# A threshold search on VectorE: each round's step taken by one two-column operation that also adds up, and the opening of a tile moved between other passes

## The chip, the cores and the metric

The kernel runs on one core of one Trainium2 chip. The metric is device time in microseconds (us), the lower the better. A core has five engines that run side by side, each in its own order: TensorE (PE, with its weight loads PEld), VectorE (DVE), ScalarE (ACT), GpSimd (POOL) and SyncE (SP, which issues transfers). They wait for one another through semaphores.

## The reference

Two graph layers over x (3327 nodes by 256 features) and an adjacency matrix of 3327 by 3327. The change lies in the first layer, which makes two steps (`s` = 0 and 1). In each step a matrix of logits is made from the current features, and of each of its rows only the largest entries are kept, as many as it takes until their softmax has a mass of 0.9:

```python
logits = Q @ W2 @ K.T / TAU
csum = jnp.cumsum(jax.nn.softmax(vals, axis=1), axis=1)      # vals: a row, sorted downwards
k_i = jnp.sum(csum < P_NUC, axis=1) + 1
masked = jnp.where(keep, logits, -jnp.inf)                   # keep: the k_i largest
A = jax.nn.softmax(masked, axis=1)
Xa = A @ Xa
```

Beside it two row- and column-normalised matrices are applied (`Rf @ Xf`, `Rb @ Xb`), the three results are mixed by small weights and summed, and a layer norm follows. The second layer is a masked attention over all 3327 nodes, after that step 1.

## The kernel before

The kernel does not sort. A tile is 128 rows of the logits (26 tiles, 3327 columns each, 3328 with one more column that is explained below). After the exponentials of a row are in SBUF, the kernel looks for a threshold `mid` by 19 rounds of bisection on a logarithmic scale (`BISECT`): a round passes over the whole row once, adds up what is at most `mid`, and moves `mid` up or down by a factor that `rate(it)` gives (`up` or `down`; the last round has a pair of its own). A last pass, `cut`, sets what is at most the threshold to zero.

The tiles are taken in nine groups `g` of three (`TRIPLES`; the last group, `LAST`, has two). In a group, VectorE searches for the tiles of role 0 and role 1, ScalarE for the tile of role 2, at the same time. Both write their order out by hand:

- VectorE, `for g in range(LAST)` (L860 to L873). `begin(g, r)` (L713) opens a tile with two one-column operations: L715 writes -0.1 Z into the 3328th column of the row, so that the sum in a pass comes out above or below zero (Z is the row's sum), and L716 writes the first `mid`. Then 38 passes, roles 0 and 1 in turn: `evaluate` (L726) is the pass, a SCALAR_TENSOR_TENSOR over 3328 columns that adds up into `mass`; `judge` (L733) turns `mass` into `hit`, `move` (L738) turns `hit` into the new `mid`. `move` of one role stands behind the next pass of the other role, so that it waits for nothing. Between a pass and its `judge` stands what `between(g, b)` has for this beat (`b` = 0 to 37): `take` (L705), which brings 512 columns of the next group's logits out of PSUM, `highest` (L711), which makes the maximum of a row of them, the `cut` of the group before's role 2 (L781), `scale`, and small operations of the other work.
- After the passes come `cut(g, 0)`, `move` of role 1, `cut(g, 1)`, and then the next group's `begin(g + 1, 0)`.
- The last group has one tile for VectorE (`alone`, L748) and one for ScalarE. ScalarE does the first ten rounds of its tile (`FIRST_PART`), VectorE all 19 of its own; then VectorE takes over the other tile (`take_over`, L755) and does the last nine rounds itself (`go_on`, L765 to L770). In these rounds there is no second tile to alternate with: pass, judge and move stand in one chain.
- ScalarE (L674 to L688) needs two passes over 3327 columns a round (L679, L685) and five small operations (L535 to L550) for its tile, and in between (`fill`) it evacuates transposed blocks (L558) and makes the exponentials of the next group's tiles (L523).
- TensorE makes the logits, transposes the cut rows (L972), multiplies them (L983) and sweeps the two normalised matrices (L939) in each beat's idle time.

GpSimd has little to do in this layer: in step 0 small copies (L500), in step 1 transfers that add into DRAM.

## Time and profile before

| | |
|---|---|
| time, median of 3 runs | 3704.87 us (3702.70 to 3707.47) |
| profiled execution, its own time | 3701.07 us |
| its span | 3699.3 us |
| VectorE busy | 3446.8 us, 93% of the span |
| ScalarE busy | 3145.3 us, 85% |
| TensorE busy | 2920.7 us, 79% |
| GpSimd busy | 408.9 us, 11% |
| the 608 passes of L726 | 2236.9 us, 3679 ns each |
| the 646 one-column moves, L738 | 101.9 us, 158 ns each |
| the 646 one-column judgements, L733 | 96.9 us, 150 ns each |
| search of step 0, of step 1 | about 70 to 1549 us, about 1594 to 3064 us |

How to read it: busy is the sum of the durations in the records, where the end of one instruction can overlap the start of the next, so two short operations cost an engine less than their durations say. What an operation costs is read from the starts of the instructions around it. The share of an engine over the whole span is a mean over phases with different limits; what matters here is what happens inside the two searches.

### The profile page before, as it was taken

What the parts mean: (1) busy time and instruction counts of PE and PEld (TensorE: products, weight loads), DVE (VectorE), ACT (ScalarE), POOL (GpSimd) and SP (SyncE); (2) the same over time, 40 slices, a digit from 0 to 9 for tenths busy, and PEclk for the clock granted to TensorE, in tenths of its full rate; (3) what the DMA queues carried; (4) which work ended last, traced back from release to release, by engine and by line L of the source; (5) the groups of instructions that cost most, each with busy time, mean ns of one, the idle gap of its engine ahead of it and who ended that gap; (6) DMA issues with size and microseconds to landing.
All of it is one profiled execution on the core that took longest, in us unless ns stands there. A gap on an engine that the chain in (4) does not pass through costs nothing. (4 is left out here: it accounts for less than half of the span.)

```text
span 3699.3 us, 42354 instructions
## 1 busy us (share of the span) xinstructions
PE 2920.7 (79%) x14004; PEld 2065.5 (56%) x14004; DVE 3446.8 (93%) x4688; ACT 3145.3 (85%) x4587; POOL 408.9 (11%) x457
## 2 busy tenths in 40 slices
PE   6578787887878787638879797888879744799998
PEld 4466666675757566413536354444536434577887
DVE  7999999999999999699999999999999994577887
ACT  6999999999999999489999999999999972354443
POOL 3000000000000000000000000000000003244444
PEclk9779898898989898769989898989999877999999
DMA  2112121312222220072121121212121104355563
GB/s 94 65 57 89 62 93 64 101 55 86 68 77 91 68 89 14 32 209 61 38 47 39 42 55 36 49 36 49 37 54 38 33 5 128 99 161 187 197 215 102
DMA packets 157021, 288.52 MB, mean 78 GB/s; under 512 B 14081, under 2 KB 93377, under 8 KB 153409
## 3 DMA queue, kind: packets, MB, share of 16 engines
q1 hardware_dynamic: 120400, 205.97, 17.8%
q10 hardware_dynamic: 21744, 62.79, 4.9%
q0 software_dynamic: 14656, 17.04, 3.3%
q8 instruction: 111, 1.82, 0.2%
q14 instruction: 110, 0.89, 0.1%
HBM read 232.80 MB, written 59.77 MB: 79 GB/s over the span
## 5 line engine op out<-in xcount | busy, mean ns | idle before, releaser
L726 DVE SCALAR_TENSOR_TENSOR s_dump<-s_rows,s_mid 128x3328 bf16<-128x3328 f32 x608 | 2236.9, 3679 | 2.1 <-issue 0.8
L679 ACT ACTIVATE s_adump<-s_rows,s_mid 128x3327 int8<-128x3327 f32 x324 | 995.1, 3071 | 10.5
L685 ACT ACTIVATE s_adump<-s_rows,s_mid 128x3327 int8<-128x3327 f32 x324 | 991.0, 3059 | 0.0
L939 PE MATMUL bank<-x,s_slab 128*128 128x512 f32 x1352 | 626.8, 607 | 0.0
L983 PE MATMUL bank<-hb,s_wT 128*128 128x256 f32 x1352 | 351.3, 404 | 118.0 <-ACT s_wT L558 117.9
L939 PEld LDWEIGHTS bank<-x,s_slab 128*128 128x128 f32 x1352 | 263.6, 196 | 276.5 <-issue 264.5
L983 PE MATMUL bank<-xab,s_wT 128*128 128x256 f32 x1352 | 349.7, 403 | 72.1 <-ACT s_wT L558 72.1
L939 PE MATMUL bank<-hb,s_slab 128*128 128x257 f32 x1352 | 361.7, 409 | 0.0
L916 PE MATMUL bank<-kh,qs 128*128 128x512 f16 (+1 forms) x364 | 144.2, 396 | 272.2 <-DVE s_rows L705 262.3
L972 PE MATMUL bank<-ident,s_rows 128*128 128x128 f32 x1352 | 227.5, 295 | 158.4 <-DVE s_rows L781 157.4
L983 PEld LDWEIGHTS bank<-hb,s_wT 128*128 128x128 f32 x1352 | 254.6, 199 | 171.3 <-ACT s_wT L558 84.9
L983 PEld LDWEIGHTS bank<-xab,s_wT 128*128 128x128 f32 x1352 | 258.6, 202 | 116.5 <-issue 42.7
L939 PEld LDWEIGHTS bank<-hb,s_slab 128*128 128x128 f32 x1352 | 276.8, 208 | 61.6 <-issue 16.9
L972 PEld LDWEIGHTS bank<-ident,s_rows 128*128 128x128 f32 x1352 | 185.1, 155 | 223.4 <-DVE s_rows L781 165.7
L558 ACT ACTIVATE s_wT<-bank 128x512 f32<-128x512 f32 (+1 forms) x364 | 199.4, 550 | 94.4 <-PE bank L972 94.2
L1421 ACT ACTIVATE e_wh<-bank 128x512 f16<-128x512 f32 (+1 forms) x182 | 101.3, 565 | 201.9 <-PE bank L1553 201.5
L705 DVE TENSOR_SCALAR_CACHE_REDUCE s_rows<-bank 128x512 f32<-128x512 f32 (+1 forms) x364 | 233.8, 647 | 11.7 <-PE bank L917 10.3
L916 PEld LDWEIGHTS bank<-kh,qs 128*128 128x128 f16 x364 | 44.3, 122 | 354.9 <-DVE s_rows L705 320.2
L500 POOL COPY qs<-s_q 64x128 f16<-64x128 f16 x26 | 53.5, 2058 | 1468.2 <-ACT s_q L624 1468.2
L1370 POOL TENSOR_TENSOR e_rows<-e_rows,e_adj 128x3328 f32<-128x3328 f32 x25 | 181.2, 7248 | 233.7 <-ACT e_rows L1382 233.7
L944 PEld LDWEIGHTS bank<-hb,strip 128*128 128x128 f32 x1352 | 192.6, 200 | 13.9
L781 DVE SCALAR_TENSOR_TENSOR s_rows<-s_rows,s_mid 128x3328 f32<-128x3328 f32 x52 | 191.4, 3681 | 0.7
(183 smaller groups left out, 4740.4 us busy)
## 6 DMA issues: line engine op xcount, KB each, us to landing
s_slab<-adjT_dram SPq DMA_DIRECT2D x104, 448.0 KB, 3.9
s_slab<-adjT_dram SPq DMA_DIRECT2D x104, 384.0 KB, 3.6
e_adj<-adjR_dram ACTq DMA_DIRECT2D x23, 1664.0 KB, 7.2
strip<-adjR_dram SPq DMA_DIRECT2D x52, 448.0 KB, 3.5
strip<-adjR_dram SPq DMA_DIRECT2D x52, 384.0 KB, 3.3
e_ring<-sc_d SPq DMA_DIRECT2D x72, 256.0 KB, 5.7
sc_d<-e_stage SPq DMA_DIRECT2D x60, 256.0 KB, 2.4
su_d<-s_su_out ACTq DMA_DIRECT2D x26, 256.0 KB, 2.0
```

The lines of the kernel that those rows point to most:

```text
L558: nc.scalar.activation(wT[:, n % 2, 0:w], bank_of("quad", n)[:, 0:w], ACT.Copy).then_inc(S["ev_done"], 1)
L679: nc.scalar.activation(adump[:], row(g, r), ACT.Sign, bias=st(mid, g, 2), accum_out=cnt[:]).then_inc(S["a_eval"], 1)
L685: nc.scalar.activation(adump[:], row(g, r), ACT.Relu, bias=st(mid, g, 2), accum_out=gap[:]).then_inc(S["a_eval"], 1)
L705: nc.vector.tensor_scalar(rows[:, home(g, r), ch * CH:ch * CH + w], psL[n % 2][:, 0:w], 1.0, None, ALU.mult, ALU.max, accum_out=mx[:, home ...
L726: nc.vector.scalar_tensor_tensor(out=dump[:], in0=wide_row(g, r), scalar=st(mid, g, r), in1=wide_row(g, r), op0=ALU.is_le, op1=ALU.mult, a ...
L781: nc.vector.scalar_tensor_tensor(out=wide_row(g, r), in0=wide_row(g, r), scalar=st(mid, g, r), in1=wide_row(g, r), op0=ALU.is_gt, op1=ALU. ...
L916: nc.tensor.matmul(psL[n % 2][:, 0:w], lhs, kh2[:, cols], start=True, stop=False)
L939: ins = nc.tensor.matmul(acc, slab[:, i % NSLAB, j - PIECES[p], :], s_op[:, j, 0:SN], start=False, stop=(j == NT - 1))
L944: ins = nc.tensor.matmul(psS[t % 2][:, SN + j:SN + j + 1], strip[:, i % 2, k * P:(k + 1) * P], s_op[:, 0, D:SN], start=False, stop=(j == N ...
L972: ins = nc.tensor.transpose(bank[:, k * P:(k + 1) * P], rows[:, home(g, r), j * P:(j + 1) * P], ident[:])
L983: ins = nc.tensor.matmul(psA[f % 2][:, 0:D], wT[:, n % 2, k * P:(k + 1) * P], a_op[:, j, 0:D], start=(j == 0), stop=(j == NT - 1))
L1370: nc.gpsimd.tensor_tensor(em[:, t % 3], em[:, t % 3], adj[:, t % 3], ALU.mult).then_inc(S["w_ready"], 1)
```

## The change

It does three things, in both steps.

1. **A round's step.** `judge` and `move` go. In their place stand `scale_sides`, a TENSOR_TENSOR of two columns that makes `(up - down) * mid` and `down * mid` (the two factors come from a table `rates` of [128, 19, 2]), and `settle`, a SCALAR_TENSOR_TENSOR of two columns. Its first operand is `sure`, whose column 0 is the pass's sum and whose column 1 is the constant -1; each is compared with zero, multiplied with the sides, and the two products are added up straight into `mid`. `scale_sides` needs only the old `mid` and stands right behind the pass, `settle` stands where `judge` stood and waits for the pass and for `scale_sides`. The `move` of the other role behind a pass is gone. An accumulating operation is recorded with a second one, DVE_READ_ACCUMULATOR, as the passes are.
2. **Openings.** `begin(g, 1)` stands behind the first pass of role 0 instead of behind that pass's judgement, and `begin(g + 1, 0)` between `cut(g, 0)` and `cut(g, 1)` (for the last group it stays behind `cut(g, 1)`).
3. **Constants.** The table and the two -1 columns are filled by 40 one-column MEMSETs on GpSimd, at the start of each step; VectorE waits for all of them once, before its first `begin`.

The sizes of the passes, the cuts, the takes and all work of ScalarE and TensorE are what they were; seven one-column tiles of ScalarE now lie side by side in one tile `little`.

```diff
+        little = sb(tag + "little", [P, 7], F32)
+        cnt, gap, base, over, sgn, fac, mean = (little[:, k:k + 1] for k in range(7))
+        trio = sb(tag + "trio", [P, 3, 2, 2], F32)
+        sure, sides_of, moves = ([trio[:, k, r] for r in range(2)] for k in range(3))
+        rates = sb(tag + "rates", [P, BISECT, 2], F32)
...
+            for r in range(2):
+                nc.gpsimd.memset(sure[r][:, 1:2], -1.0).then_inc(S["rates_ready"], 1)
+            for it in range(BISECT):
+                up, down = rate(it)
+                nc.gpsimd.memset(rates[:, it, 0:1], up - down).then_inc(S["rates_ready"], 1)
+                nc.gpsimd.memset(rates[:, it, 1:2], down).then_inc(S["rates_ready"], 1)
...
-                                               op0=ALU.is_le, op1=ALU.mult, accum_out=st(mass, g, r)).then_inc(mass_done[r], 1)
-
-            def judge(g, it, r):
-                n = BISECT * g + it
-                up, down = rate(it)
-                dve.wait_ge(mass_done[r], n + 1)
-                nc.vector.tensor_scalar(st(hit, g, r), st(mass, g, r), 0.0, up - down, ALU.is_le, ALU.mult).then_inc(hit_ready[r], 1)
-
-            def move(g, it, r):
-                n = BISECT * g + it
-                dve.wait_ge(hit_ready[r], n + 1)
-                nc.vector.scalar_tensor_tensor(out=st(mid, g, r), in0=st(hit, g, r), scalar=rate(it)[1], in1=st(mid, g, r),
-                                               op0=ALU.add, op1=ALU.mult).then_inc(mid_ready[r], 1)
+                                               op0=ALU.is_le, op1=ALU.mult, accum_out=sure[r][:, 0:1]).then_inc(mass_done[r], 1)
+
+            def scale_sides(g, it, r):
+                nc.vector.tensor_tensor(sides_of[r], rates[:, it], st(mid, g, r).to_broadcast([P, 2]), ALU.mult).then_inc(sides_ready[r], 1)
+
+            def settle(g, r, n):
+                dve.wait_ge(mass_done[r], n)
+                dve.wait_ge(sides_ready[r], n)
+                nc.vector.scalar_tensor_tensor(out=moves[r], in0=sure[r], scalar=0.0, in1=sides_of[r], op0=ALU.is_le, op1=ALU.mult,
+                                               accum_out=st(mid, g, r)).then_inc(mid_ready[r], 1)
...
-                judge(LAST, it, 0)
-                move(LAST, it, 0)
+                scale_sides(LAST, it, 0)
+                settle(LAST, 0, n + 1)
...
+            dve.wait_ge(S["rates_ready"], 2 * BISECT + 2)
+            begin(0, 0)
             for g in range(LAST):
-                begin(g, 0)
                 for it in range(BISECT):
                     for r in range(2):
-                        if it == 0 and r == 1:
+                        evaluate(g, it, r)
+                        if it == 0 and r == 0:
                             begin(g, 1)
-                        evaluate(g, it, r)
-                        if it + r >= 1:
-                            move(g, it + r - 1, 1 - r)
+                        scale_sides(g, it, r)
                         between(g, 2 * it + r)
-                        judge(g, it, r)
+                        settle(g, r, BISECT * g + it + 1)
                 cut(g, 0)
-                move(g, BISECT - 1, 1)
+                if g + 1 < LAST:
+                    begin(g + 1, 0)
                 cut(g, 1)
```

`go_on` is changed in the same way as `alone`. In the changed program the lines are shifted: the pass is L736, `scale_sides` L740, `settle` L745, `begin` L725 and L726, `take` L715, `cut` L784, the pass of `alone` L755. The tile names in the rows below are the program's: `s_mass`, `s_hit`, `s_mid` the small columns, `s_trio` the new tile that holds `sure`, the sides and the products.

First place: VectorE in step 0, group 0, a round with nothing between pass and judgement, and one that has a take in it. Before:

```order
L738 SCALAR_TENSOR_TENSOR s_mid<-s_hit,s_mid 128x1 [waits s0_hit1]
L733 TENSOR_SCALAR s_hit<-s_mass 128x1 [waits s0_mass0]
L726 SCALAR_TENSOR_TENSOR s_dump,s_mass<-s_rows,s_mid 128x3328 [waits s0_mass0,s0_mid1]
L738 SCALAR_TENSOR_TENSOR s_mid<-s_hit,s_mid 128x1 [waits s0_hit0]
L705 TENSOR_SCALAR s_rows,s_mx<-bank 128x512 [waits s0_lg_done]
L733 TENSOR_SCALAR s_hit<-s_mass 128x1 [waits s0_mass1]
L726 SCALAR_TENSOR_TENSOR s_dump,s_mass<-s_rows,s_mid 128x3328 [waits s0_mass1,s0_mid0]
```

And with the change:

```order
L740 TENSOR_TENSOR s_trio<-s_rates,s_mid 128x2
L745 SCALAR_TENSOR_TENSOR s_trio,s_mid<-s_trio 128x2 [waits s0_sides0,s0_mass0]
L736 SCALAR_TENSOR_TENSOR s_dump,s_trio<-s_rows,s_mid 128x3328 [waits s0_mass0,s0_mid1]
L740 TENSOR_TENSOR s_trio<-s_rates,s_mid 128x2
L715 TENSOR_SCALAR s_rows,s_mx<-bank 128x512 [waits s0_lg_done]
L745 SCALAR_TENSOR_TENSOR s_trio,s_mid<-s_trio 128x2 [waits s0_sides1,s0_mass1]
L736 SCALAR_TENSOR_TENSOR s_dump,s_trio<-s_rows,s_mid 128x3328 [waits s0_mass1,s0_mid0]
```

The one-column move behind a pass has become the two-column scaling of the same role, which waits for nothing, and the judgement ahead of the next pass has become the step itself, which waits for two things.

Second place: VectorE at the end of group 0 and the opening of group 1 (`s0_exp_done` is the exponentials of the tile that is opened). Before:

```order
L733 TENSOR_SCALAR s_hit<-s_mass 128x1 [waits s0_mass1]
L781 SCALAR_TENSOR_TENSOR s_rows,s_kept<-s_rows,s_mid 128x3328 [waits s0_mid0]
L738 SCALAR_TENSOR_TENSOR s_mid<-s_hit,s_mid 128x1 [waits s0_hit1]
L781 SCALAR_TENSOR_TENSOR s_rows,s_kept<-s_rows,s_mid 128x3328 [waits s0_mid1]
L715 TENSOR_SCALAR s_rows<-s_Z 128x1 [waits s0_exp_done]
L716 TENSOR_SCALAR s_mid<-s_Z 128x1
L726 SCALAR_TENSOR_TENSOR s_dump,s_mass<-s_rows,s_mid 128x3328 [waits s0_mass1,s0_begun0]
L733 TENSOR_SCALAR s_hit<-s_mass 128x1 [waits s0_mass0]
L715 TENSOR_SCALAR s_rows<-s_Z 128x1 [waits s0_exp_done]
L716 TENSOR_SCALAR s_mid<-s_Z 128x1
L726 SCALAR_TENSOR_TENSOR s_dump,s_mass<-s_rows,s_mid 128x3328 [waits s0_mass0,s0_begun1]
```

And with the change:

```order
L740 TENSOR_TENSOR s_trio<-s_rates,s_mid 128x2
L745 SCALAR_TENSOR_TENSOR s_trio,s_mid<-s_trio 128x2 [waits s0_sides1,s0_mass1]
L784 SCALAR_TENSOR_TENSOR s_rows,s_kept<-s_rows,s_mid 128x3328 [waits s0_mid0]
L725 TENSOR_SCALAR s_rows<-s_Z 128x1 [waits s0_exp_done]
L726 TENSOR_SCALAR s_mid<-s_Z 128x1
L784 SCALAR_TENSOR_TENSOR s_rows,s_kept<-s_rows,s_mid 128x3328 [waits s0_mid1]
L736 SCALAR_TENSOR_TENSOR s_dump,s_trio<-s_rows,s_mid 128x3328 [waits s0_mass1,s0_begun0]
L725 TENSOR_SCALAR s_rows<-s_Z 128x1 [waits s0_exp_done]
L726 TENSOR_SCALAR s_mid<-s_Z 128x1
L740 TENSOR_TENSOR s_trio<-s_rates,s_mid 128x2
L745 SCALAR_TENSOR_TENSOR s_trio,s_mid<-s_trio 128x2 [waits s0_sides0,s0_mass0]
```

The two opening operations of role 0 went from behind the second cut to ahead of it, and those of role 1 from behind the judgement to ahead of the step.

Third place: VectorE in step 0, the last group, its tile opened and searched alone. Before:

```order
L715 TENSOR_SCALAR s_rows<-s_Z 128x1 [waits s0_exp_done]
L716 TENSOR_SCALAR s_mid<-s_Z 128x1
L748 SCALAR_TENSOR_TENSOR s_dump,s_mass<-s_rows,s_mid 128x3328 [waits s0_mass1,s0_begun0]
L733 TENSOR_SCALAR s_hit<-s_mass 128x1 [waits s0_mass0]
L738 SCALAR_TENSOR_TENSOR s_mid<-s_hit,s_mid 128x1 [waits s0_hit0]
L748 SCALAR_TENSOR_TENSOR s_dump,s_mass<-s_rows,s_mid 128x3328 [waits s0_mid0]
```

And with the change:

```order
L725 TENSOR_SCALAR s_rows<-s_Z 128x1 [waits s0_exp_done]
L726 TENSOR_SCALAR s_mid<-s_Z 128x1
L755 SCALAR_TENSOR_TENSOR s_dump,s_trio<-s_rows,s_mid 128x3328 [waits s0_mass1,s0_begun0]
L740 TENSOR_TENSOR s_trio<-s_rates,s_mid 128x2
L745 SCALAR_TENSOR_TENSOR s_trio,s_mid<-s_trio 128x2 [waits s0_sides0,s0_mass0]
L755 SCALAR_TENSOR_TENSOR s_dump,s_trio<-s_rows,s_mid 128x3328 [waits s0_mid0]
```

The chain pass, judge, move, pass has become pass, step, pass, with the scaling beside it.

## Rows read from the trace of the kernel before

**Rows 1.** Busy time by stretch: the two searches up to the hand-over; us (instructions) per engine.
```profile
core 0: us, PE busy (x) PEld busy (x) DVE busy (x) ACT busy (x) POOL busy (x), PEclk, DMA share, GB/s
70.00:1505.00 1435.00, 1108.90 (x5456) 887.38 (x5455) 1426.64 (x1811) 1419.81 (x2066) 49.32 (x22) 0.87 0.22 72
1594.00:3023.00 1429.00, 1131.31 (x3704) 646.12 (x3705) 1418.04 (x1757) 1391.78 (x1930) 67.70 (x77) 0.90 0.22 50
```
**Rows 2.** Waits of ScalarE from 1650 to 2960 us: total, times, longest.
```profile
ACT s_wT L558 <- PE bank L972: 18.8, 20, 3.0
```
**Rows 3.** Timeline of the hand-over in both steps: start, duration, engine, line.
```profile
1501.33 0.16 DVE L789 RECIPROCAL s_rk<-s_kept 128x1 f32<-128x1 f32 x1
1505.29 0.15 DVE L755 TENSOR_SCALAR s_rows<-s_Z 128x1 f32<-128x1 f32 x1 [3.80 <-ACT s_mid L550]
...
3022.50 0.39 ACT L550 ACTIVATE s_mid<-s_sgn,s_mean,s_fac 128x1 f32<-128x1 f32 x1
3022.70 0.16 DVE L789 RECIPROCAL s_rk<-s_kept 128x1 f32<-128x1 f32 x1
3022.92 0.15 DVE L755 TENSOR_SCALAR s_rows<-s_Z 128x1 f32<-128x1 f32 x1
```
**Rows 4.** Timeline of VectorE, a plain round of step 0.
```profile
429.51 3.69 DVE L726 SCALAR_TENSOR_TENSOR s_dump<-s_rows,s_mid 128x3328 bf16<-128x3328 f32 x1
433.12 0.08 DVE L726 DVE_READ_ACCUMULATOR s_dump<-s_rows,s_mid 128x1 f32 x1
433.12 0.15 DVE L738 SCALAR_TENSOR_TENSOR s_mid<-s_hit,s_mid 128x1 f32<-128x1 f32 x1
433.24 0.15 DVE L733 TENSOR_SCALAR s_hit<-s_mass 128x1 f32<-128x1 f32 x1
433.32 3.69 DVE L726 SCALAR_TENSOR_TENSOR s_dump<-s_rows,s_mid 128x3328 bf16<-128x3328 f32 x1
```
**Rows 5.** Timeline of VectorE, a round with a take.
```profile
109.34 3.68 DVE L726 SCALAR_TENSOR_TENSOR s_dump<-s_rows,s_mid 128x3328 bf16<-128x3328 f32 x1
...
113.01 0.68 DVE L705 TENSOR_SCALAR_CACHE_REDUCE s_rows<-bank 128x512 f32<-128x512 f32 x1
...
113.62 0.15 DVE L733 TENSOR_SCALAR s_hit<-s_mass 128x1 f32<-128x1 f32 x1
113.69 3.67 DVE L726 SCALAR_TENSOR_TENSOR s_dump<-s_rows,s_mid 128x3328 bf16<-128x3328 f32 x1
```
**Rows 6.** Timeline of VectorE, the end of a group in step 1.
```profile
2929.54 3.68 DVE L781 SCALAR_TENSOR_TENSOR s_rows<-s_rows,s_mid 128x3328 f32<-128x3328 f32 x1
...
2933.34 3.68 DVE L781 SCALAR_TENSOR_TENSOR s_rows<-s_rows,s_mid 128x3328 f32<-128x3328 f32 x1
...
2937.20 3.69 DVE L748 SCALAR_TENSOR_TENSOR s_dump<-s_rows,s_mid 128x3328 bf16<-128x3328 f32 x1
```
**Rows 7.** Timeline of VectorE, a round of the last group, alone.
```profile
1419.30 3.69 DVE L748 SCALAR_TENSOR_TENSOR s_dump<-s_rows,s_mid 128x3328 bf16<-128x3328 f32 x1
...
1423.03 0.15 DVE L733 TENSOR_SCALAR s_hit<-s_mass 128x1 f32<-128x1 f32 x1
1423.21 0.16 DVE L738 SCALAR_TENSOR_TENSOR s_mid<-s_hit,s_mid 128x1 f32<-128x1 f32 x1
1423.41 3.69 DVE L748 SCALAR_TENSOR_TENSOR s_dump<-s_rows,s_mid 128x3328 bf16<-128x3328 f32 x1
```
**Rows 8.** Timeline of VectorE in the second layer: 512 columns with no accumulator.
```profile
3301.12 0.68 DVE L1514 TENSOR_TENSOR e_wl<-bank,e_wh 128x512 f16<-128x512 f32 x1
3301.72 0.68 DVE L1454 TENSOR_TENSOR e_rows<-bank,e_pen 128x512 f32<-128x512 f32 x1
```
**Rows 9.** One line: VectorE's openings, 16 groups and both last ones.
```profile
L715 DVE TENSOR_SCALAR s_rows<-s_Z x34: 142/145/151, 70.2 to 2937.0; 128x1 f32<-128x1 f32 x34
```
**Rows 10.** Timeline of GpSimd: two small MEMSETs in a row.
```profile
3092.64 0.12 POOL L1153 MEMSET m_mv<- 128x32 f32 x1 [10.53 <-POOLq L95]
3092.70 0.10 POOL L1154 MEMSET m_power<- 128x4 f32 x1
```

More of the change, by code:

```diff
@@ L391, in layer_step @@
         mx = sb(tag + "mx", [P, 6, NCH], F32)
-        nb, Z, target, mid, hit, mass, kept, rk = (
-            sb(tag + n, [P, 6], F32) for n in ("nb", "Z", "target", "mid", "hit", "mass", "kept", "rk"))
-        cnt, gap, base, over, sgn, fac, mean = (sb(tag + n, [P, 1], F32) for n in ("cnt", "gap", "base", "over", "sgn", "fac", "mean"))
+        nb, Z, target, mid, kept, rk = (
+            sb(tag + n, [P, 6], F32) for n in ("nb", "Z", "target", "mid", "kept", "rk"))
+        little = sb(tag + "little", [P, 7], F32)
[3 more added lines that the diff above has]
+        rates = sb(tag + "rates", [P, BISECT, 2], F32)
         u12 = sb(tag + "u12", [P, KC, 2 * D], F32)
@@ L423, in layer_step @@
         mass_done = [sem(f"{tag}mass{r}") for r in range(2)]
-        begun, mid_ready, hit_ready = ([sem(f"{tag}{n}{r}") for r in range(2)] for n in ("begun", "mid", "hit"))
+        begun, mid_ready, sides_ready = ([sem(f"{tag}{n}{r}") for r in range(2)] for n in ("begun", "mid", "sides"))
         def st(t, g, r):
@@ L541, in above @@
                 act.wait_ge(S["a_eval"], 2 * n + 1)
[L542 removed]
+                nc.scalar.activation(over, cnt, ACT.Identity, scale=st(mid, g, 2), bias=base).then_inc(S["a_over"], 1)
             def settle(g, n):
@@ L684, in _ @@
                     act.wait_ge(S["a_eval"], 2 * n + 1)
-                    nc.scalar.activation(adump[:], row(g, r), ACT.Relu, bias=st(mid, g, 2), accum_out=gap[:]).then_inc(S["a_eval"], 1)
+                    nc.scalar.activation(adump[:], row(g, r), ACT.Relu, bias=st(mid, g, 2), accum_out=gap).then_inc(S["a_eval"], 1)
                     for b in beats(g, 2 * it + 1):
```

27 lines of the change are left out of this document (11 added, 16 removed).

## The prediction

> **What bounds the kernel now.** I read the busy time by stretch first. In both searches, up to the point where VectorE takes over ScalarE's last tile, VectorE is busy 1426.6 of 1435 us and 1418.0 of 1429 us, ScalarE 1419.8 and 1391.8 [rows 1]. Two engines are full, so the question is which of them ends last. They search different tiles and meet at the hand-over, where VectorE needs the `mid` that ScalarE has reached after its ten rounds. The timeline there is the view that decides the case [rows 3]. In step 0 VectorE issued its last reciprocal at 1501.33 and then sat for 3.80 us until ScalarE's `mid` came. In step 1 the reciprocal stands at 3022.70; the next operation could follow 0.07 us later, as short ones do, but stands at 3022.92, just after ScalarE's `mid` (3022.50, 0.39 long): VectorE waited about 0.15 us. So up to the hand-over ScalarE's chain is the longer one, by 3.8 us in step 0 and by 0.15 us in step 1. Two things follow. Whatever VectorE gains before the hand-over gives nothing, since ScalarE's operations are not changed. And whatever it loses there is hidden for 3.8 us in step 0 and hardly at all in step 1. Behind the hand-over VectorE runs its last nine rounds and the last cut alone, and all that it gains or loses counts.
>
> **A plain round.** Before [rows 4]: the pass starts at 429.51; 3.61 us later the read of its accumulator and the other tile's move start together; the judgement waits for the read and starts 0.12 us after it; the next pass starts at 433.32. That is 3.81 us. Of the two small operations only little is seen: the move hides in the 0.12 us that the sum needs to arrive, and the next pass starts 0.20 us after the move. So the 308 ns of the two durations aren't what can be saved.
>
> With the change the scaling starts where the move did, at 3.61. The trace has no two-column TENSOR_TENSOR; the nearest row is the one-column move, 0.15 us long, with a result that a dependent pass used 0.20 us after its start [rows 4, 7]. I take 0.20. The step waits for it and starts at 3.81, not at 3.73, where the sum is there. This is the new wait: the scaling is late, not the pass. Queued behind the step is the next pass.
>
> What the step itself costs its engine is the unknown. A short operation lets the next start 0.07 us later: take to judgement to pass, 113.62 to 113.69 [rows 5]. A step is two records, the operation and the read of its accumulator (0.08 us long). The rows on what a read costs: a take of 512 columns with a read lets the next start after 0.61 us [rows 5], 512 columns without one after 0.60 us [rows 8]. So a read costs about 0.01 us behind a long operation, and I take 0.08 us for the step with its read. From above, the read could take its own slot behind so short an operation: 0.07 us as a short operation, 0.08 us by its duration. From below, the step costs no more than the judgement did, 0.07.
>
> The plain round is then 3.81 + 0.08 = 3.89 us against 3.81: **+0.077 us** (3.608 + 0.197 + 0.08 - 3.808 with one more digit, an estimate from averages over neighbouring rounds). I count plain rounds in the order of VectorE's instructions: 114 ahead of the hand-over in step 0 (91 with nothing or one tiny operation between pass and step, 23 with the maximum `highest`, which is too short to cover the scaling) and 118 in step 1 (95 and 23). That is 8.8 and 9.1 us.
>
> **A covered round.** Where a take, a cut, three reciprocals or a low part stand between, the scaling ends behind them. Before, such a round is 0.07 for the move, 0.61 for the take and 0.07 for the judgement [rows 5]; after, 0.07 for the scaling and 0.08 for the step: +0.014 us. 182 of them in step 0, 178 in step 1: 2.5 us each. The 8 first rounds of role 0 in each step have two opening operations in the same gap as before, and stay at zero.
>
> **Ends of groups.** Before [rows 6]: first cut to second 3.80 us, because the move that it needs stands between; second cut to the next pass 3.86, because the opening's `mid` is used at once. A cut by itself lets the next operation start after 3.61, as a pass does [rows 4]. After: the openings' two operations, 0.07 each, stand between the cuts, 3.745; and the pass follows the second cut after 3.61. Saved: 0.055 + 0.25 = 0.305 us at seven ends of groups, 0.055 at the eighth, where the opening stays behind the cut: **-2.2 us** in each step.
>
> **The last group.** Before [rows 7]: 4.11 us a round, of which 0.50 us are the chain behind the pass. After, the step starts at 3.81, its read at 3.89, and what needs a read starts 0.12 us behind it [rows 4]: 4.00 to 4.01. Saved **0.105 us** a round: 19 rounds ahead of the hand-over, -2.0 us, and nine behind it, -0.95 us, in each step.
>
> **The constants.** Forty MEMSETs of 0.06 us (one to the next [rows 10]) are 2.4 us on GpSimd, begun when the step's block begins, together with VectorE's 21 takes of some 15 us; the first opening stands at 70.2 us in step 0 [rows 9]. The takes hide them. If each cost 0.4 us, VectorE would begin late. In step 1 they stand ahead of GpSimd's transfers into DRAM in its queue, whose sums are read only behind the search, 1400 us later. Zero.
>
> **The sum.** Ahead of the hand-over, step 0: 8.8 + 2.5 - 2.2 - 2.0 = +7.1 us, of which ScalarE's lateness hides 3.8: +3.3. Step 1: 9.1 + 2.5 - 2.2 - 2.0 = +7.4, less 0.15: +7.2. Behind: twice -0.95. In all 3.3 + 7.2 - 1.9 = **+8.6 us**. I round to +8. ScalarE would be delayed a little itself, since the cuts and the maxima come up to some us later, but then it isn't the last. Against the profiled execution of 3701.1 us that is 3709; this execution lies 3.8 us under the median of the runs, 3704.9, so the time to be measured is **3713 us**. A measurement of this kernel tells about 0.2%, 7.4 us, from no change; the forecast lies just beyond it.
>
> **A rule to weigh.** The rows say that the read is nearly free (0.60 against 0.61 us [rows 5, 8]). The Trainium skill, in "VectorE: DVE Perf Modes", section "Rules for kernel authors", holds that fusing chained operations gains nothing and that the number of operations is what to lower; its section "Two Vector instructions with no wait between them" counts an operation that writes its accumulator out as two. By these, a round goes from two small operations to three, and the change costs a slot in every round; by the rows it costs 0.01 us. Nothing else here hangs on this rule, and the first rival below, which it favours, is priced from rows.
>
> **The rivals.**
> *The read takes a slot of its own.* For it: no row of this kernel shows a read behind a short operation; all stand behind at least 255 columns, where it could hide. Against: a read and the operation behind it start at the same moment in every row [rows 4]. Price: 0.065 to 0.083 us in each of the 608 rounds and 56 lone ones, with nothing left to hide it: +43 to +55 on top of 8, so 3756 to 3768 us. If only part of the slot shows, it lies between, from 3713 up.
> *It does not get slower.* The mechanism: the scaling's result is there when the sum is (0.12 us behind the read instead of 0.20), and the step then costs what the judgement did. For it: the rows have no scaling, and 0.20 us is that of another operation. Then rounds cost the same as before, VectorE has 4.2 us less to do ahead of each hand-over, ScalarE ends last there, and only the nine rounds behind count: -1.9 us, 3703 us. The point from which it decides: each 0.01 us off a plain round's 0.077 takes 2.3 us off the whole, so from 0.07 us downwards the loss is within 0.2%.
> *Faster.* The same, and besides ScalarE's 18.8 us of waits for TensorE's transposes in step 1 [rows 2] shrink by half, as the cuts come earlier: 3694 us. Against: the cuts would come earlier by tenths of a us within a group, and the waits are 20 of 0.94 us in the mean.
> *The change doesn't do what it says:* excluded for the order, which shows it.
>
> **Chances.** The forecast's mechanism 0.55, with a range of its own of 3708 to 3718 us; the read's slot 0.22, half of it below 3756; no slower 0.15; faster 0.04; the rest, a mishap such as late constants, 0.04. The range of 8 in 10 reaches from the third case to the lower price of the second: 3702 to 3756. Of the forecast, a good third lies within 0.2% and the rest beyond. With the third case that makes 0.37 for no change that can be told, 0.58 for slower, 0.05 for faster.
>
> **What would show it.** In the profile after: plain rounds of 3.88 to 3.89 us, with the step 0.19 to 0.20 us behind the scaling's start; rounds with a take of 4.36 to 4.37; lone rounds of 4.00; 3.61 from the second cut to the next pass; VectorE's wait at the hand-over gone in both steps, and ScalarE instead done some 3 and 7 us before it. ScalarE's and TensorE's operations keep their durations. I am wrong if the step's read pushes the next pass (a plain round of 3.95 or more), if a plain round stays at 3.81, or if VectorE still waits at L755's counterpart in step 1.

## The result and the profile after

The changed kernel takes 3748.49 us, the median of four runs (3747.52 to 3750.11), against 3705.94 us of the kernel before, run beside it (3702.70 to 3707.47): a ratio of 1.0117, with a 95% interval of 1.0105 to 1.0130. It is 1.2% slower, 43 us. The prediction had said slower, with 3713 us and a range up to 3756. The measured time lies inside that range, but far outside the 3708 to 3718 us that the prediction gave its own mechanism. The late scaling that it named is in the trace; the whole loss is five times the +8.6 us that it made of it.

The profiled execution has a span of 3746.6 us, 47.3 more than before. A plain round of VectorE shows why. Its timeline after; the columns are start, duration, engine, line, operation. Before, they are in [rows 4].

```profile
95.57 3.69 DVE L736 SCALAR_TENSOR_TENSOR s_dump<-s_rows,s_mid 128x3328 bf16<-128x3328 f32 x1
99.18 0.08 DVE L736 DVE_READ_ACCUMULATOR s_dump<-s_rows,s_mid 128x1 f32 x1
99.18 0.16 DVE L740 TENSOR_TENSOR s_trio<-s_rates,s_mid 128x2 f32<-128x2 f32 x1
99.45 0.16 DVE L745 SCALAR_TENSOR_TENSOR s_trio<-s_trio 128x2 f32<-128x2 f32 x1
...
99.59 3.69 DVE L736 SCALAR_TENSOR_TENSOR s_dump<-s_rows,s_mid 128x3328 bf16<-128x3328 f32 x1
```

The scaling (L740) starts 3.61 us behind the pass, as forecast. The step (L745) starts 0.27 us behind the scaling, not 0.20, and the next pass 0.14 us behind the step, not 0.08. So the round is 4.02 us where 3.89 were forecast and 3.81 are in [rows 4].

A round with a take, to be read against [rows 5]:

```profile
111.99 3.68 DVE L736 SCALAR_TENSOR_TENSOR s_dump<-s_rows,s_mid 128x3328 bf16<-128x3328 f32 x1
...
115.67 0.68 DVE L715 TENSOR_SCALAR_CACHE_REDUCE s_rows<-bank 128x512 f32<-128x512 f32 x1
...
116.28 0.16 DVE L745 SCALAR_TENSOR_TENSOR s_trio<-s_trio 128x2 f32<-128x2 f32 x1
...
116.36 3.68 DVE L736 SCALAR_TENSOR_TENSOR s_dump<-s_rows,s_mid 128x3328 bf16<-128x3328 f32 x1
```

Here the step stands behind the take and finds both results there; the pass follows 0.08 us later. The round is 4.37 us, 0.02 more than before, as forecast. The end of a group, against [rows 6]:

```profile
2975.77 0.16 DVE L745 SCALAR_TENSOR_TENSOR s_trio<-s_trio 128x2 f32<-128x2 f32 x1
...
2975.86 3.68 DVE L784 SCALAR_TENSOR_TENSOR s_rows<-s_rows,s_mid 128x3328 f32<-128x3328 f32 x1
...
2979.46 3.68 DVE L784 SCALAR_TENSOR_TENSOR s_rows<-s_rows,s_mid 128x3328 f32<-128x3328 f32 x1
...
2983.31 3.68 DVE L755 SCALAR_TENSOR_TENSOR s_dump<-s_rows,s_mid 128x3328 bf16<-128x3328 f32 x1
```

Cut follows cut after 3.60 us where there were 3.80 (at the seven other ends, with an opening between them, 3.73 to 3.74 us; 3.745 were forecast). The cut starts 0.09 us behind the step, while a pass starts 0.14 behind it. The cut waits for one semaphore, the pass for two: this difference was the first lead. (In the pass's code the wait for its own `mid` is written first and the wait for the other tile's pass last. The order lists of the change print the wait that is written last in front.)

The hand-over in both steps, against [rows 3]:

```profile
1528.70 0.16 DVE L792 RECIPROCAL s_rk<-s_kept 128x1 f32<-128x1 f32 x1
1529.83 0.15 DVE L762 TENSOR_SCALAR s_rows<-s_Z 128x1 f32<-128x1 f32 x1 [0.97 <-ACT s_mid L560]
...
3066.06 0.39 ACT L560 ACTIVATE s_mid<-s_little 128x1 f32<-128x1 f32 x1
...
3068.57 0.16 DVE L792 RECIPROCAL s_rk<-s_kept 128x1 f32<-128x1 f32 x1
3068.65 0.13 DVE L762 TENSOR_SCALAR s_rows<-s_Z 128x1 f32<-128x1 f32 x1
```

Before, VectorE waited 3.80 us for ScalarE in step 0. Now it still waits 0.97 us, although its own work up to there has grown by 26.5 us (first opening to last reciprocal: 71.08 to 1528.70, before 70.22 to 1501.33, and the row starts 0.9 us later because its takes do). In step 1 ScalarE's `mid` comes at 3066.06 and VectorE 2.6 us later. So ScalarE has slowed down almost as much as VectorE, though not one of its operations became longer. Busy time by stretch, up to the hand-over, against [rows 1]:

```profile
core 0: us, PE busy (x) PEld busy (x) DVE busy (x) ACT busy (x) POOL busy (x), PEclk, DMA share, GB/s
70.00:1529.00 1459.00, 1102.22 (x5458) 887.86 (x5458) 1441.77 (x2137) 1421.58 (x2064) 25.32 (x22) 0.87 0.22 71
1620.00:3068.00 1448.00, 1138.14 (x3703) 645.16 (x3702) 1431.26 (x2076) 1392.58 (x1930) 67.57 (x77) 0.90 0.21 49
```

ScalarE is busy 1421.6 us as before (1419.8), in a stretch that is 24 us longer. What it waits for, in step 0, first before and then after (total us, times, longest):

```profile
ACT s_wT L558 <- PE bank L972: 1.5, 3, 1.0
```

```profile
ACT s_wT L568 <- PE bank L976: 13.5, 10, 4.2
ACT s_su_out L611 <- PE bank L1007: 8.6, 7, 1.8
```

It waits for TensorE's transposes and products. TensorE in turn waits for VectorE to take its logits out of PSUM, and for the rows that VectorE cuts and TensorE transposes, before and after (100 to 1480 us):

```profile
PE bank L916 <- DVE s_rows L705: 113.2, 46, 27.6
PE bank L972 <- DVE s_rows L781: 42.5, 8, 7.2
```

```profile
PE bank L920 <- DVE s_rows L715: 191.6, 58, 29.4
PE bank L976 <- DVE s_rows L784: 69.1, 8, 12.9
```

This is the likely way: VectorE's takes and cuts come later, TensorE's logits, transposes and what is queued behind them come later, and ScalarE waits for TensorE. TensorE's waits for ScalarE's copies of the transposes fell at the same time, from 117.9 to 69.1 us. That ScalarE is held back by VectorE is shown by e10 below, whose edit touches VectorE's judgement alone: VectorE's own work up to the hand-over of step 0 grew by 13.5 us, and ScalarE's search by 10.7. By which of the two waits the delay is passed on, no run separates. The two searches aren't a race of two independent engines.

Where the 47.3 us lie: 23.7 between first opening and hand-over of step 0, 19.5 in step 1, 0.9 ahead of the first opening, and 3.3 behind the two hand-overs.

### The profile page after: what moved, and what is told of

Its sections match the earlier page's. It is cut to its first block and busy times, and to the rows that moved or that the text cites. A ratio compares the mean times of both kernels' runs of the same rounds, so it can differ in the third digit from the quotient of the medians.

```text
span 3746.6 us, 43766 instructions
## 1 busy us (share of the span) xinstructions
PE 2922.8 (78%) x14004; PEld 2067.3 (55%) x14004; DVE 3474.3 (93%) x5352; ACT 3148.0 (84%) x4587; POOL 386.8 (10%) x537
## 5 line engine op out<-in xcount | busy, mean ns | idle before, releaser
L736 DVE SCALAR_TENSOR_TENSOR s_dump<-s_rows,s_mid 128x3328 bf16<-128x3328 f32 x608 | 2238.5, 3682 | 1.2 <-issue 1.0
L943 PE MATMUL bank<-hb,s_slab 128*128 128x257 f32 x1352 | 352.3, 401 | 0.0
L715 DVE TENSOR_SCALAR_CACHE_REDUCE s_rows<-bank 128x512 f32<-128x512 f32 (+1 forms) x364 | 233.6, 646 | 4.8 <-PE bank L921 3.2
L784 DVE SCALAR_TENSOR_TENSOR s_rows<-s_rows,s_mid 128x3328 f32<-128x3328 f32 x52 | 191.1, 3678 | 0.1
L510 POOL COPY qs<-s_q 64x128 f16<-64x128 f16 x26 | 29.8, 1148 | 1513.1 <-ACT s_q L634 1513.1
```

Of the source, the lines that this page charges most:

```text
L715: nc.vector.tensor_scalar(rows[:, home(g, r), ch * CH:ch * CH + w], psL[n % 2][:, 0:w], 1.0, None, ALU.mult, ALU.max, accum_out=mx[:, home ...
L736: nc.vector.scalar_tensor_tensor(out=dump[:], in0=wide_row(g, r), scalar=st(mid, g, r), in1=wide_row(g, r), op0=ALU.is_le, op1=ALU.mult, a ...
L784: nc.vector.scalar_tensor_tensor(out=wide_row(g, r), in0=wide_row(g, r), scalar=st(mid, g, r), in1=wide_row(g, r), op0=ALU.is_gt, op1=ALU. ...
L943: ins = nc.tensor.matmul(acc, slab[:, i % NSLAB, j - PIECES[p], :], s_op[:, j, 0:SN], start=False, stop=(j == NT - 1))
```

## The experiments

Twelve kernels were run. The table has the mean distance from one pass of VectorE to the next, from the timeline, for rounds with nothing between pass and step (88 and 87 of them in the two steps), with a take of 512 columns (112, step 0), and in the last group, where the rounds run alone (18 or 19, step 0, ahead of the hand-over and behind it); and the median time of the runs.

| kernel | plain, step 0 / 1 | with take | alone | time, us |
|---|---|---|---|---|
| before | 3.805 / 3.816 | 4.357 | 4.107 | 3705.94 |
| changed | 4.029 / 4.023 | 4.380 | 4.080 | 3748.49 |
| e1 one wait ahead of the step | 3.889 / 3.887 | 4.379 | 4.008 | 3713.67 |
| e2 one wait ahead of the pass | 3.971 / 3.971 | 4.380 | 4.123 | 3735.27 |
| e3 both | 3.888 / 3.883 | 4.378 | 4.009 | 3712.71 |
| e4 step's waits swapped | 3.951 / 3.949 | 4.381 | 4.011 | 3723.48 |
| e12 e2 and e4 together | 3.898 / 3.900 | 4.378 | 4.048 | 3712.90 |
| e5 e3, scaling a pass earlier | 3.810 / 3.809 | 4.377 | 4.009 | 3704.81 |
| e9 before, extra wait written second | 3.808 / 3.808 | 4.357 | 4.111 | 3702.92 |
| e10 before, extra wait written first | 3.909 / 3.909 | 4.361 | 4.164 | 3722.29 |
| e6 before, openings moved | 3.804 / 3.816 | 4.361 | 4.109 | 3706.92 |
| e7 combination | 3.796 / 3.796 | 4.362 | 4.004 | 3703.48 |
| e8 combination, nine rounds | 3.797 / 3.796 | 4.362 | 4.004 | 3700.53 |
| e11 new rounds, old openings | 4.029 / 4.024 | 4.381 | 4.085 | 3750.66 |

The kernel before was at 3704.4 to 3704.9 us in the runs beside the experiments. Rounds alone vary by up to 0.04 us between the two steps of one kernel (e2: 4.123 and 4.082), plain ones by 0.01.

### e1: one wait ahead of the step

```diff
-                nc.vector.tensor_tensor(sides_of[r], rates[:, it], st(mid, g, r).to_broadcast([P, 2]), ALU.mult).then_inc(sides_ready[r], 1)
+                nc.vector.tensor_tensor(sides_of[r], rates[:, it], st(mid, g, r).to_broadcast([P, 2]), ALU.mult).then_inc(mass_done[r], 1)
...
-                dve.wait_ge(mass_done[r], n)
-                dve.wait_ge(sides_ready[r], n)
+                dve.wait_ge(mass_done[r], 2 * n)
```

> The changed kernel, but the scaling and the pass count up the same semaphore and the step waits for it once, instead of for two semaphores. Theory A (a second wait costs a place in the engine's queue of about 0.05 us wherever the engine has just been held): the step stands 0.20 us behind the scaling instead of 0.27, a plain round takes about 3.95 us instead of 4.02 to 4.03, a lone round 4.01 instead of 4.08; 232 plain and 56 lone rounds, so 15 to 20 us less than the changed kernel's 3748. Theory B (a dependent operation simply has to stand 0.27 us behind this TENSOR_TENSOR): the round stays at 4.02, the time at 3748.

Measured: 3713.67 us, ratio 1.0023 (1.0013 to 1.0034) to the kernel before. Timeline of a plain round:

```profile
94.38 3.68 DVE L736 SCALAR_TENSOR_TENSOR s_dump<-s_rows,s_mid 128x3328 bf16<-128x3328 f32 x1
...
97.98 0.15 DVE L740 TENSOR_TENSOR s_trio<-s_rates,s_mid 128x2 f32<-128x2 f32 x1
98.17 0.16 DVE L744 SCALAR_TENSOR_TENSOR s_trio<-s_trio 128x2 f32<-128x2 f32 x1
...
98.26 3.68 DVE L736 SCALAR_TENSOR_TENSOR s_dump<-s_rows,s_mid 128x3328 bf16<-128x3328 f32 x1
```

The step stands 0.19 us behind the scaling, and the pass 0.09 behind the step: 3.88 us, the forecast of a plain round to the hundredth. Theory B falls: the dependency itself takes 0.19, where 0.20 was taken from the move in [rows 4, 7]. The gain is 35 us, about twice what theory A had, because the pass's 0.055 us went too, although the pass still has its two waits here. The expectation had missed that.

### e2, e3: no double wait ahead of the pass, and both

```diff
-if n + r >= 1:
-    dve.wait_ge(mass_done[1 - r], n + r)
```

> The changed kernel without the pass's wait for the other tile's pass, which the step ahead of it has waited for already; the pass keeps its wait for its own mid. Theory A (each wait is a place in the queue, and shows where the engine has no lead): the pass stands 0.09 us behind the step instead of 0.14, as the cut does, which has one wait; a plain round takes 3.97 to 3.98 us; about 12 us less than 3748. Theory B (the 0.14 us are the step's read, which takes a slot of its own): no change, 4.02 and 3748.

> The changed kernel with both of the above: one wait ahead of the step, one ahead of the pass. Theory A: scaling at 3.61 us, step at 3.81, next pass at 3.90: plain rounds of 3.89 to 3.90, the 3.89 that was forecast; 232 of them at 0.13 us less make 30 us, so about 3718 us, 10 to 15 above the kernel before. Theory B: 4.02 and 3748. If the two savings don't add up, one wait hides behind the other: 3.93 to 3.98 and 3725 to 3740 us.

Measured: e2 3735.27 us, ratio 1.0080 (1.0060 to 1.0100); e3 3712.71 us, ratio 1.0020 (1.0010 to 1.0030). The timeline of e2:

```profile
98.73 0.15 DVE L738 TENSOR_TENSOR s_trio<-s_rates,s_mid 128x2 f32<-128x2 f32 x1
99.00 0.16 DVE L743 SCALAR_TENSOR_TENSOR s_trio<-s_trio 128x2 f32<-128x2 f32 x1
...
99.09 3.68 DVE L734 SCALAR_TENSOR_TENSOR s_dump<-s_rows,s_mid 128x3328 bf16<-128x3328 f32 x1
```

The pass now stands 0.09 us behind the step, the step still 0.27 behind the scaling. So the 0.14 us weren't the read. Theory A holds for e2, with 13 us saved, and for e3's rounds. But e3 is no better than e1. In these kernels the pass's second wait shows only where the step ahead of it has a second wait too; e9 below shows that this alone is not enough.

### e4, e12: the order of the step's two waits

```diff
-dve.wait_ge(mass_done[r], n)
 dve.wait_ge(sides_ready[r], n)
+dve.wait_ge(mass_done[r], n)
```

> The changed kernel with the step's two waits in the other order: first the one for the scaling, then the one for the pass. Both are over when the scaling's result is there, about 0.20 us behind its start. Theory A (a place in the queue for the second wait, whichever it is): the step still stands 0.25 to 0.27 us behind the scaling, rounds of 4.00 to 4.03. A rival (only the wait that ends last counts if it stands first in the queue, since the other is then passed at once): 0.20 us behind the scaling, 3.95.

> The changed kernel with two edits: the step's waits in the order scaling, pass, and the pass without its wait for the other tile's pass. The step keeps two semaphores. Theory A (a second wait costs 0.07 us only where it stands ahead and is the one held, and the next instruction's second wait shows 0.055 us only behind such a double wait): step 0.20 us behind the scaling, pass 0.085 us behind the step, plain rounds of 3.89, 3713 us, the same as with one semaphore for both. Rival (the merged semaphore itself was what saved time): 3.95 and 3723 us, as with the order alone.

Measured: e4 3723.48 us in one run; e12 3712.90 us, ratio 1.0023 (1.0011 to 1.0034). Timeline of e4:

```profile
98.29 0.15 DVE L740 TENSOR_TENSOR s_trio<-s_rates,s_mid 128x2 f32<-128x2 f32 x1
98.49 0.16 DVE L745 SCALAR_TENSOR_TENSOR s_trio<-s_trio 128x2 f32<-128x2 f32 x1
...
98.63 3.69 DVE L736 SCALAR_TENSOR_TENSOR s_dump<-s_rows,s_mid 128x3328 bf16<-128x3328 f32 x1
```

The order of two lines is worth 25 us, by one run of e4. With the wait for the scaling written first, the step stands 0.20 us behind it; theory A as I had it, a price for any second wait, is wrong for the step, and the rival is right. The pass keeps its 0.14 us. e12 drops the pass's second wait as well and comes to 3.90 us and e3's time, with two semaphores still in the step: what counts is not how many there are but which one stands alone. (e12's profiled execution was an outlier, 3720.79 us against 3712.3 to 3713.8 in its seven others; its rounds are from that one.)

### e9, e10: the same two orders in the kernel before

This is the test of the rule on a kernel that has no scaling and no read in its step. In e9 the added wait stands behind the one for the pass; in e10 the same line stands ahead of it.

```diff
                 dve.wait_ge(mass_done[r], n + 1)
+                dve.wait_ge(begun[r], 2 * (g + 1))
```

> The kernel before, whose judgement waits for a second semaphore besides its pass, one that has long been reached (the tile's opening), written behind the wait for the pass. In the changed kernel the step's two waits cost 0.07 us in the order pass, scaling and nothing in the order scaling, pass. Theory A (of two waits, the one written last is passed ahead of the instruction in a queue place of its own, and costs 0.07 us only if it is itself the one that is held): here the held one, for the pass, is written first, so the judgement stays 0.12 us behind the read; the double wait of the next pass may now show, 0.05 us: plain rounds of 3.81 to 3.86, 3704 to 3716 us. Theory B (any second wait costs 0.07 us): 3.88, and 3720 us. Theory C (a wait that is already reached costs nothing): 3.81 and 3705.

> The same as the run before, with the two waits of the judgement in the other order: the one for the opening, long reached, first, the one for the pass, which is held, last. Theory A: the judgement starts 0.19 us behind the pass's read instead of 0.12, a plain round takes 3.88 to 3.93 us: +16 to +28 us on 232 rounds, 3720 to 3733 us. Theory B: 3.88, 3720, as the other order. Theory C: 3.81 and 3705.

Measured: e9 3702.92 us, ratio 0.9995 (0.9985 to 1.0006); e10 3722.29 us, ratio 1.0047 (1.0031 to 1.0063). Timelines of e9 and of e10, from the end of a pass:

```profile
430.31 0.15 DVE L739 SCALAR_TENSOR_TENSOR s_mid<-s_hit,s_mid 128x1 f32<-128x1 f32 x1
430.43 0.15 DVE L734 TENSOR_SCALAR s_hit<-s_mass 128x1 f32<-128x1 f32 x1
430.51 3.69 DVE L726 SCALAR_TENSOR_TENSOR s_dump<-s_rows,s_mid 128x3328 bf16<-128x3328 f32 x1
```

```profile
433.73 0.15 DVE L739 SCALAR_TENSOR_TENSOR s_mid<-s_hit,s_mid 128x1 f32<-128x1 f32 x1
433.92 0.15 DVE L734 TENSOR_SCALAR s_hit<-s_mass 128x1 f32<-128x1 f32 x1
434.02 3.68 DVE L726 SCALAR_TENSOR_TENSOR s_dump<-s_rows,s_mid 128x3328 bf16<-128x3328 f32 x1
```

In e9 nothing changes. In e10 the judgement stands 0.19 us behind the read instead of 0.12 and the pass 0.10 behind the judgement instead of 0.08: a round of 3.91 us. The wait that was added is the same, and it is long reached in both. So it is the order that counts.

The trace shows why. The wait that is written last is a record of its own on VectorE's sequencer, an EVENT_SEMAPHORE at the line of that wait. One line's records by count, duration in ns, and first and last start; the step's wait for the scaling in the changed kernel, then the judgement's last wait in e9 and in e10:

```profile
L744 DVEq EVENT_SEMAPHORE  x664: 21/21/21, 75.3 to 3105.4; - x166
```

```profile
L733 DVEq EVENT_SEMAPHORE  x646: 21/21/21, 71.1 to 3017.2; - x162
```

```profile
L733 DVEq EVENT_SEMAPHORE  x646: 21/21/21, 74.6 to 3038.7; - x162
```

In e9 the first of them is passed when the first pass has just started (71.09 us); in e10 it is held until that pass's sum is there (its read starts at 74.44). Where these records stand in a plain round, in us behind the start of the scaling (of the `move` in the kernel before, e9 and e10), the median of the 175 plain rounds of both steps (in e9 of the 161 whose record is passed during the pass):

| kernel | step's own record passed | step or judgement | pass's own record passed | next pass |
|---|---|---|---|---|
| before | none | 0.118 | 0.132 | 0.198 |
| e9 | 3.5 earlier | 0.118 | 0.132 | 0.197 |
| e10 | 0.121 | 0.189 | 0.228 | 0.294 |
| changed | 0.195 | 0.268 | 0.341 | 0.407 |
| e1 | none | 0.190 | 0.206 | 0.276 |
| e2 | 0.194 | 0.267 | none | 0.353 |
| e4 | 0.120 | 0.193 | 0.266 | 0.332 |
| e12 | 0.123 | 0.196 | none | 0.281 |

Two things can be read from it. First, the separate record is passed at the moment at which a single wait would have released the instruction (0.12 for the sum, 0.19 for the scaling), and the instruction follows 0.07 us later. If the wait held longest is in this record, the 0.07 us are lost (changed kernel, e2, e10). If it is the shorter one, they lie inside the longer wait (e4, e12), and if it has long been reached, they are gone by before the instruction's turn (e9). Second, the pass's record. It stands 0.015 us behind the step or judgement where that has no record of its own or passed it long ago, 0.07 behind it in the changed kernel and e4, and 0.04 in e10; the pass follows 0.066 to 0.07 us behind its record in all. So the pass's second wait costs its 0.055 us not because two neighbours have two waits each, as in e9 too, but where the step's record was passed only just before the step.

The Trainium skill, in "Perfetto Trace Analysis", section "Identifying Dependency Chains", says that an instruction that waits on several engines may have semaphore instructions with its further wait conditions put in ahead of it. The trace agrees, with 664 such records for 664 steps, although both semaphores are counted up by VectorE itself. The Trainium skill's "VectorE: DVE Perf Modes", section "The DRAIN you can't avoid", holds that a semaphore behind each operation costs nothing extra. That was measured with one semaphore to an operation; with two, e9 agrees, and in e10 the same pair costs 18 us, so here the measurement decides.

### e5: the scaling a pass earlier

In the groups, `scale_sides` of one role stands behind the other role's pass, on top of e3, and waits for its `mid` itself:

```diff
...
-scale_sides(g, it, r)
+    scale_sides(g, 0, 0)
+if r == 0:
+    scale_sides(g, it, 1)
+elif it + 1 < BISECT:
+    scale_sides(g, it + 1, 0)
```

> As the kernel with one wait each ahead of step and pass, and the scaling moved out of the chain: in the groups it stands behind the other tile's pass, where the kernel before had its move, so its result is there a whole pass earlier. Theory A (what is left of the loss, 3.89 against 3.81 us in a plain round, is the scaling's result coming at 3.81 instead of the sum's at 3.73): the step starts 0.12 us behind the pass's read, the next pass 0.09 us later, a plain round takes 3.82; 232 of them give back 15 to 18 us of VectorE's time; then ScalarE ends last at the hand-overs again, and the whole is 3700 to 3705 us, level with the kernel before. Rival (the step's start is set by the sum's read and two operands of two columns, not by the scaling): the round stays at 3.89 and the time at 3713.

Measured: 3704.81 us, ratio 0.9999 (0.9990 to 1.0008).

```profile
93.97 3.68 DVE L734 SCALAR_TENSOR_TENSOR s_dump<-s_rows,s_mid 128x3328 bf16<-128x3328 f32 x1
...
97.57 0.15 DVE L742 TENSOR_TENSOR s_trio<-s_rates,s_mid 128x2 f32<-128x2 f32 x1
97.69 0.16 DVE L749 SCALAR_TENSOR_TENSOR s_trio<-s_trio 128x2 f32<-128x2 f32 x1
...
97.77 3.68 DVE L734 SCALAR_TENSOR_TENSOR s_dump<-s_rows,s_mid 128x3328 bf16<-128x3328 f32 x1
```

The step stands 0.12 us behind the pass's read, and a plain round is 3.80 us. The rival falls: the rest of the loss was the late scaling. With this the new rounds are level with the old ones, and no better: in e7 below, with one wait each, the old ones take 3.796 us, 0.014 less.

### e6: the openings alone

```diff
+begin(0, 0)
 for g in range(LAST):
-    begin(g, 0)
...
     move(g, BISECT - 1, 1)
+    if g + 1 < LAST:
+        begin(g + 1, 0)
     cut(g, 1)
```

> The kernel before with only the openings moved: begin of role 1 behind the first pass, begin of the next group's role 0 behind the first cut and the move, ahead of the second cut. VectorE has about 0.3 us less to do at each of seven ends of groups, 2 us a step. Theory A (ScalarE's mid comes last at both hand-overs, so VectorE's gain becomes a longer wait there): 3704 to 3705 us, within 0.05% of the kernel before, VectorE's wait at the hand-over of step 0 up from 3.8 to about 6 us. Rival B (both engines move together, since ScalarE waits for rows that VectorE cuts and for maxima that it makes, so what VectorE gains reaches ScalarE too): 3700 to 3701 us, and the wait stays near 3.8.

Measured: 3706.92 us, ratio 1.0003 (0.9994 to 1.0012). The hand-over of step 0:

```profile
1500.91 0.16 DVE L789 RECIPROCAL s_rk<-s_kept 128x1 f32<-128x1 f32 x1
1507.12 0.15 DVE L755 TENSOR_SCALAR s_rows<-s_Z 128x1 f32<-128x1 f32 x1 [6.05 <-ACT s_mid L550]
```

VectorE is at its last reciprocal only 0.4 us earlier than before, ScalarE's `mid` comes 1.8 us later, and the wait is 6.05 us. The whole gains nothing, as theory A says; that ScalarE comes later although VectorE doesn't is not explained. In step 1 the gain went elsewhere. VectorE's waits for TensorE's logits in that search, before and with the openings moved:

```profile
DVE s_rows L705 <- PE bank L917: 6.9, 7, 2.2
```

```profile
DVE s_rows L705 <- PE bank L919: 12.1, 9, 3.0
```

The ends of groups in this search are 0.25 us shorter and their first rounds 0.19, 3.2 us together; the waits ahead of the takes grew by 5.2 us. I hadn't foreseen this one: a faster VectorE runs into TensorE.

### e7, e8: the best parts together

The kernel before's `judge` and `move` in the groups, the openings moved, no double wait ahead of the pass, and the new step with one wait only in the rounds alone; e8 also gives ScalarE nine rounds of its last tile in step 0 (`PARTS = (9, 10)` in place of `FIRST_PART = 10`).

```diff
-                settle(g, r, BISECT * g + it + 1)
+                judge(g, it, r)
...
-                scale_sides(LAST, it, 0)
-                settle(LAST, 0, n + 1)
+                step(it, 0, BISECT * LAST + 2 * (it + 1))
```

> A combination: the kernel before's judge and move in the groups of two tiles, the openings moved, no double wait ahead of a pass, and the new step with one wait only in the rounds that run alone (19 ahead of the hand-over and nine behind it). Alone rounds 4.01 instead of 4.11. Theory A (ScalarE last at the hand-over): only the rounds behind it count, 2 times 9 times 0.10 = 1.9 us: 3702 to 3703 us, with VectorE's wait at step 0's hand-over near 8 us. Rival B (ScalarE follows VectorE): about 4 us more, 3698.

> The combination before, and ScalarE does nine instead of ten rounds of its last tile in step 0, VectorE ten instead of nine. ScalarE's round there takes 8.2 us, VectorE's 4.0. Theory A: ScalarE's mid comes 8.2 us earlier, which takes VectorE's wait of about 8 us to nearly nothing, and VectorE has 4.0 us more to do: 4 us less than the combination with ten rounds, 3698 to 3699 us, which would be faster than both kernels. Rival B (the wait was not 8 but about 4 us): no difference, 0 to 0.5 us.

Measured: e7 3703.48 us, ratio 0.9996 (0.9987 to 1.0005); e8 3700.53 us, ratio 0.9986 (0.9978 to 0.9995). The hand-over of step 0, first in e7, then in e8 (with ScalarE's `mid`):

```profile
1499.63 0.17 DVE L802 RECIPROCAL s_rk<-s_kept 128x1 f32<-128x1 f32 x1
1505.72 0.15 DVE L773 TENSOR_SCALAR s_rows<-s_Z 128x1 f32<-128x1 f32 x1 [5.93 <-ACT s_mid L562]
```

```profile
1496.19 0.39 ACT L562 ACTIVATE s_mid<-s_little 128x1 f32<-128x1 f32 x1
...
1499.36 0.16 DVE L802 RECIPROCAL s_rk<-s_kept 128x1 f32<-128x1 f32 x1
1499.44 0.14 DVE L773 TENSOR_SCALAR s_rows<-s_Z 128x1 f32<-128x1 f32 x1
```

A round alone takes 4.00 us instead of 4.11. In e7 that mostly lengthens the wait, to 5.93 us (8 were expected). In e8 ScalarE is 2.9 us early, VectorE goes straight on, and the hand-over is 6.3 us earlier, for one round of 4.0 us more behind it. That leaves 2.3; the medians differ by 3.0. e8 beats both kernels, by 0.14% over the kernel before: within the bound of 0.2%, though its interval leaves out 1.

### e11: the new rounds with the old openings

> The changed kernel with the openings where the kernel before had them: begin of role 0 behind both cuts, begin of role 1 ahead of its first pass; the new rounds stay. Theory A (VectorE is last at the hand-over now, by 17 us in step 1, and level in step 0, where ScalarE follows it): the 0.25 us at each of 14 ends of groups, between second cut and next pass, come back: 3.5 us more than the changed kernel's 3748.5, 3752 us. Rival B (the openings gain nothing here either, as in the kernel before): 3748 to 3749.

Its edit is the reverse of e6's, on the changed kernel. Measured: 3750.66 us, ratio 1.0123 (1.0106 to 1.0140), against 1.0117 with the openings moved. The difference of 2.2 us lies between the two theories and inside the intervals, so the whole doesn't tell. The expectation misread a row: VectorE isn't 17 but 2.6 us behind ScalarE in step 1, since a later `mid` of ScalarE stands at 3066.06. The rounds do show the openings' worth: the end of a group in step 1 takes 11.42 us, with the openings moved 11.30, and the first round of a group 4.21 instead of 4.13.

## Why the prediction was partly right

- **That it gets slower, and by the late scaling:** right in the sign and in part of the mechanism. The scaling's result comes later than the sum, and the step waits for it. e5 takes this away and brings the round back to 3.81. But this part is worth 0.08 of the 0.22 us that a plain round lost.
- **The time and the range:** that 3748 us lies inside 3702 to 3756 is luck. The upper end is the lower price of the read's own slot, a rival that did not happen. The prediction's own sign of being wrong, a plain round of 3.95 us or more, came true with 4.02, though not by the read, to which it had put it down.
- **The size of the plain round's term, +0.077 us:** wrong, it was +0.22 in step 0 and +0.21 in step 1. The step that failed is the reading "The step waits for it and starts at 3.81". It counted results and slots, but not waits. The changed step waits for two semaphores, and the one held longest is written last (0.07 us); and behind it the pass's second wait, which cost less than 0.01 us in the kernel before, costs 0.055. With one wait ahead of the step the same round measures 3.887, the forecast's 3.89. The text names what the step waits for, so the order of its two waits was there to be asked about; the rows of before have no instruction whose last written wait was the one held longest, though the kernel's trace has the separate records of the passes (L725, 606 of them).
- **The step with its read, 0.08 us:** right. e1 to e3 have 0.09 from step to pass, the judgement had 0.08: the read costs about 0.01 us. The rival of the read's own slot, which the Trainium skill's rule in "VectorE: DVE Perf Modes", section "Two Vector instructions with no wait between them", favoured, is false: the round with a take would have grown by its 0.065 us too, and grew by 0.02.
- **Covered rounds, +0.014:** right in kind, +0.023 in step 0 with 512 columns. In step 1 they even became shorter (4.405 to 4.372), as VectorE no longer waits there for TensorE.
- **Ends of groups, -0.305:** -0.38 in step 0, -0.16 in step 1, from the last pass ahead of the cuts to the first one behind them. In step 1 nothing covers the step ahead of the first cut, so the late scaling and the 0.07 us are in it; from cut to pass it is as forecast. Step 0 gained 0.07 more than forecast; its ends have two TENSOR_TENSORs in them, and the 14 other rounds with such a pair became shorter by 0.06 as well (5.18 to 5.12). Why is open.
- **Rounds alone, -0.105:** -0.03 in step 0, -0.02 in step 1; with one wait -0.10. The same term again.
- **"ScalarE's lateness hides 3.8":** wrong. ScalarE came 24.5 us later in step 0 and kept VectorE waiting for 0.97 us, and in step 1 it was done 2.1 us ahead of VectorE, where the forecast had 3 and 7 us. The forecast held that it "would be delayed a little itself"; it is tied to VectorE, by the waits through TensorE, and follows it nearly one to one (24.5 for 26.5 us; in step 1 it took 17.4 us more, VectorE 19.5). This also means that e1's 3713.67 us against the 3713 forecast is in part luck: its hand-over in step 0 came 6.3 us late instead of 3.3.
- **Constants, zero:** they end long before the first opening; the 0.9 us by which this one is late is already in the takes ahead of it. The 3.3 us lost behind the two hand-overs, where 1.9 were to be gained, are not settled. Four rounds behind the first hand-over that have other operations in them are part of it, with 0.6 us together, nearly all of it in one.

## What to carry to other kernels

Where an instruction of VectorE waits for two semaphores, write the wait that will be held longest first, and drop waits that an earlier instruction on the same engine has made already; in this chain of short operations the order of two lines was worth 0.07 us a link, 25 us in all. Count the waits of a changed chain beside its operations, and look for the separate semaphore records at their lines. And before calling an engine's loss hidden behind another, ask whether that other is fed by it.

## What the runs showed of the hardware

- Of an instruction's two waits, the one written last is a record of its own ahead of it. If that one is held longest, the instruction starts 0.07 us later (changed kernel, e2, e10); if it has long been reached, it costs nothing (e9, where the added wait is hidden).
- A second such record right behind the first costs the next instruction 0.055 us more (changed kernel against e2, e4 against e12), 0.025 in e10, and nothing when the first was passed long before (e9).
- The accumulator's read behind a two-column operation costs VectorE 0.01 to 0.02 us (step to pass 0.086 in e3, judgement to pass 0.073 in e7; with a take 0.082 and 0.066), though its record is 0.08 us long.
- A two-column TENSOR_TENSOR has its result ready for a dependent operation 0.19 to 0.20 us after its start (e1 to e3); the one-column operations of [rows 7] have 0.18 and 0.20.
